# Decoder cross attention rebuilt by key tiles, in four 32-row groups of heads

**Trace summary.** How to read it: one execution, slowest core, us unless ns; L and a number is a source line. 1 busy time by engine, 2 the same in 40 slices (tenths; PEclk the granted TensorE clock), 3 DMA queues, 4 the chain that set the end, 5 groups by cost and what they waited for, 6 DMA issues and landing times. The chain is left out here.

```text
span 5179.7 us, 194750 instructions
## 1 busy us (share of the span) xinstructions
PE 4545.6 (88%) x72650; PEld 2608.3 (50%) x72650; DVE 3820.0 (74%) x8367; ACT 3149.7 (61%) x5798; POOL 1301.1 (25%) x2275
## 2 busy tenths in 40 slices
PE   2648999999999999999999999998778664999968
PEld 0224555555555555555555555554333352666646
DVE  5538888888888898888888988996233353777732
ACT  0325787877777777777777877876344212444422
POOL 0553332332332332323323323320221110000000
PEclk9668999999999999999999999999899867999978
DMA  4341111111111111111111111110332103000012
GB/s 97 114 117 48 41 45 45 44 47 44 39 47 48 41 47 42 45 49 41 42 47 42 47 47 39 45 42 17 103 98 85 49 4 91 25 23 15 13 28 71
DMA packets 198674, 260.94 MB, mean 50 GB/s; under 512 B 116647, under 2 KB 155927, under 8 KB 197752
## 3 DMA queue, kind: packets, MB, share of 16 engines
q0 software_dynamic: 91136, 145.97, 11.0%
q1 hardware_dynamic: 106744, 103.53, 7.3%
HBM read 187.53 MB, written 61.49 MB: 48 GB/s over the span
## 5 line engine op out<-in xcount | busy, mean ns | idle before, releaser
L624 DVE CUSTOM_DVE_ANT_0 a_ps<-a_ps,strip 121x722 f32<-121x722 f32 (+1 forms) x3072 | 2744.9, 932 | 355.1 <-PE a_ps L675 240.8
L764 ACT ACTIVATE probs<-b_ps 121x482 f32<-121x482 f32 (+3 forms) x4608 | 2472.8, 571 | 692.9 <-PE b_ps L693 393.3
L690 PE MATMUL b_ps<-queries,keys 111*32 111x482 bf16 (+3 forms) x18432 | 1802.9, 368 | 44.7 <-PE o_ps L704 39.6
L675 PE MATMUL a_ps<-keys,queries 108*32 108x361 bf16 (+1 forms) x24576 | 1542.8, 322 | 57.2 <-DMA v_in<-d_v 30.8
L704 PE MATMUL o_ps<-probs,values 121*32 121x361 f32 x12288 | 1226.1, 467 | 0.4 <-ACT probs L764 0.4
L675 PEld LDWEIGHTS a_ps<-keys,queries 108*32 108x32 bf16 (+1 forms) x24576 | 577.1, 96 | 638.1 <-DVE tops L624 367.1
L690 PEld LDWEIGHTS b_ps<-queries,keys 111*32 111x32 bf16 (+1 forms) x18432 | 553.8, 96 | 511.4 <-ACT probs L764 275.2
L693 PE MATMUL b_ps<-band,ident 96*32 96x284 bf16 (+43 forms) x8704 | 655.2, 247 | 3.3 <-issue 3.0
L507 POOL DMA_DIRECT2D queries<-d_qp x384 | 223.7, 583 | 1246.0 <-PEq L734 1204.9
L704 PEld LDWEIGHTS o_ps<-probs,values 121*32 121x32 f32 x12288 | 381.3, 111 | 165.8 <-ACT probs L764 1.0
L624 DVE DVE_READ_ACCUMULATOR2_ANT tops<- 121x1 f32 (+1 forms) x3072 | 432.7, 141 | 1.5 <-issue 1.5
(11 more groups left out here) (238 smaller groups left out, 3375.7 us busy)
## 6 DMA issues: line engine op xcount, KB each, us to landing
band<-d_band POOLq DMA_DIRECT2D x128, 213.0 KB, 3.0
queries<-d_qp POOLq DMA_DIRECT2D x384, 67.7 KB, 2.6
keys<-d_kp POOLq DMA_DIRECT2D x384, 67.7 KB, 2.8
strip<-in_line POOLq DMA_DIRECT2D x48, 328.0 KB, 3.9
keys<-d_step POOLq DMA_DIRECT2D x128, 101.5 KB, 3.2
x_bias<-in_cross_line SPq DMA_DIRECT2D x4, 2256.2 KB
d_att<-result SPq DMA_DIRECT2D x512, 11.3 KB
d_shift<-turned SPq DMA_DIRECT2D x384, 2.2 KB
```

Of the source, the lines that this page charges most:

```text
L624: nc.vector.tensor_tensor_reduce(out=block_ps, in0=block_ps, in1=strip[i][0:rows, x0:x0 + HALF].rearrange("p (c x) -> p c x", c=2), scale= ...
L675: last = nc.tensor.matmul(a_ps[p:p + w, 2 * half + c, 0:KC], queries[j][0:A_ROWS, KT * t + p:KT * t + p + w], keys[j][0:A_ROWS, HALF * hal ...
L690: last = nc.tensor.matmul(b_ps[p:p + w, c, 0:QL[c]], keys[j][0:ROWS, KT * t + p:KT * t + p + w], queries[j][0:ROWS, QS[c]:QS[c] + QL[c]], ...
L764: nc.scalar.activation(probs[0:rows, t % 2, QS[c]:QS[c] + QL[c]], b_ps[0:rows, c, 0:QL[c]], ACT.Exp).then_inc(exp_out, 1)
```

**Old kernel.**

- time, median of 3: 5171.63 us (5165.06 to 5173.05)
- the profiled execution: own time, span: 5181.35 us, 5179.7 us
- TensorE busy: 4545.6 us (88%)
- VectorE busy: 3820.0 us (74%)
- ScalarE busy: 3149.7 us (61%)
- GpSimd busy: 1301.1 us (25%)
- 4240 to 4340 us: TensorE, VectorE, ScalarE busy: 17.93, 10.80, 4.74 us of 100
- 4440 to 4800 us: TensorE, VectorE, ScalarE busy: 355.23, 264.58, 155.47 us of 360
- granted clock, 4440 to 4800 us: 0.99

**Task.**

```python
cb = _rel_bias(dec_rel_cross, Tt, Ts)       # by clipped distance: constant where key - query >= 127
# in _mha, for q of the target and k, v of the memory, hd = 8:
scores = jnp.einsum('bhqd,bhkd->bhqk', q, k) / jnp.sqrt(hd)
scores = scores + bias[None]
attn = jax.nn.softmax(scores, axis=-1)
out = jnp.einsum('bhqk,bhkd->bhqd', attn, v)
```

**Change tried.** The cross attention is rebuilt. The unit is now a tile of 121 keys for all 16 heads of a batch, which lie in four groups of four heads, each group on 32 rows of TensorE. The scores are computed twice. `maximum` computes them with the queries across the partitions, 482 columns of one head in each group at a time, and VectorE takes only their maximum (with the bias added in the first 482 columns, where it varies; the constant edge is subtracted from it). This runs 14 tiles ahead. `scores` computes them with the keys across the partitions; bias (tiles 0 and 1 only) and minus the maximum are added by further fp32r matmuls, each number in two pieces. The scores of a tile come in two halves of two groups, and each half waits for its own exponential of the tile before. ScalarE writes the probabilities ready for the product with the values, which carry a column of ones for each pair of heads, so that the sum comes with the product. `context_phase` writes the values in that layout, 136 instead of 128 wide. Loops are unrolled.

```diff
-        vc, vl = (sb(f"c_{n}", [KT, NC, 4, D], fp32) for n in ("vc", "vl"))
+        vc, vl = sb("c_vc", [KT, NC, 4, H // 2, PAIR], fp32), sb("c_vl", [KT, NC, 4, D], fp32)
...
+XSLOTS = 3
+PAIR = 2 * HD + 1
+GROUPS = 4
+GHEADS = H // GROUPS
+X0, XC = 482, 481
+AHEAD = NT + 2
+LAG = 3
+BANKS = 3
...
+        s_ps = ctx.enter_context(nc.psum_tensor("x_s_ps", [128, GROUPS, 512], fp32))
+        m_ps = ctx.enter_context(nc.psum_tensor("x_m_ps", [128, BANKS, 512], fp32))
         o_ps = ctx.enter_context(nc.psum_tensor("x_o_ps", [128, 512], fp32))
...
         @block.sync
+            sp.dma_start(edge[:, :], m.inputs["cross_edge"].to_broadcast([128, H])).then_inc(const_in, 16)
+            sp.dma_start(masks[:, :, :], m.inputs["cross_masks"].rearrange("p (k h) -> p k h", k=2)).then_inc(const_in, 16)
+            load(0)
+            for k in range(GHEADS):
+                src = bass.AP(m.inputs["cross_line"].tensor, k * Q * (X0 + Q) + Q - 1, [[X0 + Q - 1, Q], [GHEADS * Q * (X0 + Q), GROUPS], [1, X0]])
+                sp.dma_start(bias[:, k:H:GHEADS, :], src).then_inc(bias_in[k], 16)
+            load(1)
+            for t in range(2):
+                src = bass.AP(m.inputs["cross_turn"].tensor, (1 - t) * KT + KT - 1, [[TURNS - 1, KT], [KT * TURNS, H], [1, Q]])
+                sp.dma_start(bias_t[:, t, :, :], src).then_inc(turn_in, 16)
+            load_values(0)
+            sp.dma_start(sel[:, :, :, :], m.inputs["cross_sel"].rearrange("p (k e c) -> p k e c", k=2, e=4)).then_inc(sel_in, 16)
...
         @block.tensor
+            def maximum(v, t, groups):
+                k, c = t // 3, t % 3
...
+                lo, w = (0, X0) if c == 0 else (X0 + XC * (c - 1), XC)
+                for g in groups:
+                    bank = next_bank(place(v, t, g))
+                    nc.tensor.matmul(m_ps[0:Q, bank, 0:w], qs[v % XSLOTS][32 * g:32 * g + 32, k, :], keys[v % XSLOTS][32 * g:32 * g + 32, lo:lo + w], start=True, stop=True).then_inc(full, 1)
...
+            def scores(b, t, half):
+                j, n, rows = b % XSLOTS, NT * b + t, rows_of(t)
+                groups = range(2 * half, 2 * half + 2)
+                if t == 0:
+                    pe.wait_ge(shifted, b + 1)
+                if n:
+                    pe.wait_ge(exp_out, 2 * n - 1 + half)
+                if t < 2:
...
+                    for piece in (bias_h, bias_l):
+                        for g in groups:
+                            nc.tensor.matmul(s_ps[0:rows, g, 0:GHEADS * Q], unit[0:KT, 0:rows].bitcast(fp32r),
+                                             piece[:, t, GHEADS * g:GHEADS * g + GHEADS, :].rearrange("p h x -> p (h x)").bitcast(fp32r),
+                                             start=piece is bias_h, stop=False, skip_group_check=True)
+                for g in groups:
+                    nc.tensor.matmul(s_ps[0:rows, g, 0:GHEADS * Q], keys[j][32 * g:32 * g + 32, KT * t:KT * t + rows],
+                                     qs[j][32 * g:32 * g + 32, :, :].rearrange("p h x -> p (h x)"), start=t >= 2, stop=False, skip_group_check=True)
+                for g in groups:
+                    last = nc.tensor.matmul(s_ps[0:rows, g, 0:GHEADS * Q], ones[32 * g:32 * g + 8, 0:rows].bitcast(fp32r),
+                                            shift[b % 2][32 * g:32 * g + 8, :, :].rearrange("p h x -> p (h x)").bitcast(fp32r), start=False, stop=True, skip_group_check=True)
+                last.then_inc(scored, 1)
+
+            def multiply(b, t):
+                n, rows = NT * b + t, rows_of(t)
+                pe.wait_ge(exp_out, 2 * n + 2)
...
+                for r in range(2):
+                    for i in range(4):
+                        p = 4 * r + i
+                        last = nc.tensor.matmul(o_ps[32 * i:32 * i + PAIR, 2 * Q * r:2 * Q * r + 2 * Q], vals[b % 2][0:rows, t, PAIR * p:PAIR * p + PAIR],
+                                                probs[n % 2][0:rows, p // 2, 2 * Q * (p % 2):2 * Q * (p % 2) + 2 * Q], start=(t == 0 and r == 0), stop=(t == NT - 1), skip_group_check=True)
+                last.then_inc(multiplied, 1)
+
+            pe.wait_ge(sel_in, 16)
+            pe.wait_ge(filled, 3)
+            for n in range(AHEAD):
+                maximum(n // NT, n % NT, range(GROUPS))
+                if n == NT:
+                    specials(1)
+            for n in range(B * NT):
+                ahead = n + AHEAD
+                v, t = ahead // NT, ahead % NT
+                scores(n // NT, n % NT, 0)
+                if v < B:
+                    maximum(v, t, range(2))
+                scores(n // NT, n % NT, 1)
+                if n:
+                    multiply((n - 1) // NT, (n - 1) % NT)
+                if v < B:
+                    maximum(v, t, range(2, GROUPS))
+                if t == 0:
+                    specials(v)
...
         @block.scalar
+            for n in range(B * NT):
+                rows = rows_of(n % NT)
+                if n >= 2:
+                    act.wait_ge(multiplied, n - 1)
+                for i in range(2):
+                    act.wait_ge(scored, 2 * n + i + 1)
+                    nc.scalar.activation(probs[n % 2][0:rows, 2 * i:2 * i + 2, :], s_ps[0:rows, 2 * i:2 * i + 2, 0:GHEADS * Q], ACT.Exp).then_inc(exp_out, 1)
+                if n % NT == 1 and n > NT:
+                    copy_result(n // NT - 1)
...
         @block.vector
+            def maximum(v, t):
+                k, c = t // 3, t % 3
+                for g in range(GROUPS):
+                    h, n = GHEADS * g + k, place(v, t, g)
...
+                    dve.wait_ge(full, n + 1)
+                    if c == 0:
+                        nc.vector.tensor_tensor_reduce(out=m_ps[0:Q, n % BANKS, 0:X0], in0=m_ps[0:Q, n % BANKS, 0:X0], in1=bias[:, h, :], scale=1.0, scalar=-3e38,
+                                                       op0=ALU.add, op1=ALU.max, accum_out=tops[v % 2][:, h, 0:1]).then_inc(emptied, 1)
+                    else:
+                        nc.vector.tensor_reduce(tops[v % 2][:, h, c:c + 1], m_ps[0:Q, n % BANKS, 0:XC], AX.X, ALU.max).then_inc(emptied, 1)
```

More of the change, by code:

```diff
@@ L44 @@
 G0 = STRIP0 + KT - 1
-DTS = dict(fp32=mybir.dt.float32, bf16=mybir.dt.bfloat16)
+DTS = dict(fp32=mybir.dt.float32, bf16=mybir.dt.bfloat16, fp32r=mybir.dt.float32r)
 class Mem:
@@ L932, in keys_values @@
                     full = w // KT
[L933 to L936, removed]
+                    dst = (lambda rows, t, many: v[0:rows, c, t:t + many, :, 0:2 * HD]) if v is vc else (
+                        lambda rows, t, many: v[0:rows, c, t:t + many, :].rearrange("p t (g x) -> p t g x", g=H // 2))
+                    for rows, t, many in [(KT, 0, full)] + ([(w - KT * full, full, 1)] if w % KT else []):
+                        last = nc.scalar.activation(dst(rows, t, many), v_ps[0:rows, D * t:D * (t + many)].rearrange("p (t g x) -> p t g x", t=many, g=H // 2), ACT.Copy)
                     last.then_inc(v_out, 1)
@@ L1256, in target_cross_phase @@
         sem = lambda name: nc.alloc_semaphore(f"x_{name}")
[L1257 to L1267, removed]
@@ L1279, in target_cross_phase @@
-        block = ctx.enter_context(nc.Block())
[L1281 to L1287, removed]
+        keys = [sb(f"keys{j}", [128, T]) for j in range(XSLOTS)]
+        qs = [sb(f"qs{j}", [128, GHEADS, Q]) for j in range(XSLOTS)]
+        vals = [sb(f"vals{j}", [KT, NT, H // 2 * PAIR]) for j in range(2)]
@@ new lines, in target_cross_phase @@
+        probs = [sb(f"probs{j}", [KT, GROUPS, GHEADS * Q]) for j in range(2)]
+        bias = sb("bias", [Q, H, X0])
+        bias_t = sb("bias_t", [KT, 2, H, Q])
+        bias_h, bias_l = sb("bias_h", [KT, 2, H, Q]), sb("bias_l", [KT, 2, H, Q])
+        edge = sb("edge", [128, H])
+        masks = sb("masks", [128, 2, GHEADS])
+        sel = sb("sel", [128, 2, 4, 128])
+        unit, ones = sb("unit", [128, 128]), sb("ones", [128, KT])
+        tops = [sb(f"tops{i}", [Q, H, 3]) for i in range(2)]
@@ new lines, in target_cross_phase @@
+        (const_in, sel_in, turn_in, turn_low, turn_high, turn_ready, biased, dve_biased, filled, masked, full, emptied, topped, split_step, shifted,
+         scored, exp_out, multiplied, copied, inverted, scaled, att_out) = (sem(n) for n in (
+             "const_in", "sel_in", "turn_in", "turn_low", "turn_high", "turn_ready", "biased", "dve_biased", "filled", "masked", "full", "emptied", "topped", "split_step", "shifted",
+             "scored", "exp_out", "multiplied", "copied", "inverted", "scaled", "att_out"))
@@ new lines, in target_cross_phase, with place, place_turn @@
+        bias_in = [sem(f"bias_in{k}") for k in range(GHEADS)]
+        loaded = [sem(f"loaded{j}") for j in range(XSLOTS)]
+        v_loaded = [sem(f"v_loaded{j}") for j in range(2)]
+        block = ctx.enter_context(nc.Block())
+        def place(v, t, g):
+            before = GROUPS * (NT * min(v, B) + (t if v < B else 0)) + g
+            turns = max(0, min(v + (t >= 1), B + 1) - 1)
```

(171 more changed lines are left out.)

101 lines of the change are left out of this document (35 added, 66 removed).

**Outcome.** Faster: a run takes 2.8% less time than it did.

The kernel takes 5023.11 us (median of 4, 5016.4 to 5026.71) against 5170.56 us before (median of 4): a ratio of 0.9715, 95% interval 0.9698 to 0.9732, so 147 us less. The forecast was 4,883 us, 288 us less.

What follows compares the result with a forecast made beforehand. TensorE was taken to limit the cross attention: loads 62, maxima ahead 37, 82 tiles 262, last 14 tiles 34, end 5 make 400 us instead of 688, so the kernel takes 4,883 us, between 4,790 and 5,020.

Steps and rivals of the forecast that it cites:

- the sign: Whole kernel: predicted faster with chance 0.93, same 0.01, slower 0.06.
- I take 3.2 us per tile: Cross attention: time per key tile, from near 2.7 us of TensorE work plus losses from halves and three maximum banks.
- 82 full tiles 262: Cross attention: the 82 tiles scored while maxima also run were to take 262 us, at 3.2 us each.
- the last 14 tiles 34: Cross attention: the last 14 tiles were to take 34 us, with 5 us more for the end.
- 14 tiles of maxima ahead 37 us: Start of the cross attention: 14 tiles of maxima computed ahead were to take 37 us; VectorE needs 2.6 us per tile.
- Loads 62 us: Start of the cross attention: loads were to take 62 us, with less bias but more constants ahead of the first matmul.
- VectorE and ScalarE per operation: Cross attention: add-and-maximum 0.71 us, plain maximum 0.55, exponential about 0.85; per tile VectorE 2.6 us, ScalarE 1.7, hidden.
- The context stage "under 5 us": Context stage: the extra value column and its stores were to add under 5 us.
- Row groups one behind the other, 5,300 us: Cross attention rival: row groups do not overlap, 96 tiles and loads make 820 us, the kernel 5,300 us; chance 6%.
- the 0.7 of that sum: In the rival without row-group overlap: shifts take 0.7 us per tile, beside 6.4 for scores and maxima and 0.8 for products.

**Why the prediction was wrong.**

The main cause of the measured outcome: scores and maxima on 32 of TensorE's 128 rows let four groups of heads run in it at once. With the same matmuls on all 128 rows the kernel took 5334.0 us, with groups 5023.1, before the rebuild 5170.6. The forecast had this mechanism and the sign right. What it missed is the size, 147 us against 288, because a batch of twelve key tiles takes 54.1 us and not 38.4.

- **"I take 3.2 us per tile", "82 full tiles 262", "the last 14 tiles 34".** This step failed: 301 us with the end, measured 432 (376 for the 82 tiles, 56 for the last 14 and the end). Five things stand behind it; they overlap in part, so their prices do not add up exactly.
  - *Three PSUM banks for the maxima of four groups.* The forecast named this loss and put it, with the halves, at 0.5 us on 2.7. A middle tile (neither the first two nor the last two of a batch) took 3.66 us. The matmul of group 1's maximum waits for the bank of the tile before's group 2, and the scores and products behind it in the queue wait too: VectorE started on that bank at 4564.07 and was done at 4564.73, the held matmul started at 4564.79, with the second half of the scores 0.01 us behind it. With the maxima of one group left out, so that every group has its own bank, a tile took 2.67 us, the kernel 4932.1 us and the stage 444.4 us instead of 532.0; what four groups would take with a bank each was not measured. VectorE reading a quarter of each maximum brought only 3.28 us a tile and 4980.0 us, because the matmul that filled the bank has itself just ended. Issuing the held maximum one place later brought 3.58 us a tile and 5008.1 us: the products waited instead. The Trainium skill says of this ("TensorEngine Tiling (Array Packing)", Gotcha 1: PSUM Pressure) that row tiles write to different PSUM banks and so raise the pressure on them; the trace agrees, with VectorE waiting 90.2 us for these matmuls and their weight loads 42.7 us for VectorE.
  - *The bias matmuls.* The diff shows eight of them on 121 rows in key tiles 0 and 1 of every batch, and the sum has no term for them. They part the maxima of two groups from the scores of the other two, which otherwise run side by side. Those tiles took 6.53 and 6.16 us; without these matmuls the stage took 487.0 us, 45 us less, and the kernel 4967.8 us. By themselves they are an estimated 23 us (128 of them, started 0.18 us apart).
  - *The copy of a batch's result.* The first products of a batch waited up to 1.4 us for ScalarE to copy the batch before out of PSUM, 9.9 us in all. The sum has no term for it.
  - *The end of a batch.* The turned maxima and the eight small matmuls that add up a product (16 instructions, 2.03 us) stand in TensorE's queue, and one interval takes 7.4 us in five of the eight batches. The sum had nothing for it. No run took it out; it fell to 5.65 us where one group's maxima were left out, still 3.0 us above a tile of that run.
  - *The clock at both ends.* The granted clock was 0.50 until 4389.5 us, and the first two tiles took 10.36 and 8.68 us instead of 6.53 and 6.16. In the profiled execution it was 0.50 again from 4758.1 to 4778.6 us, in the last batch: tiles without maxima took 3.44 to 3.72 us there and 2.11 to 2.59 behind it, at 1.00. The forecast had 2.4 for these.
- **"14 tiles of maxima ahead 37 us".** Measured 54. The forecast took VectorE's pace, 2.6 us a tile. VectorE needs that (2.45 us for four), but two things kept it waiting. The granted clock is 0.50 for the whole stretch, and a maximum's matmul instruction lasts 1.0 to 1.1 us instead of 0.56; and the three banks hold here too. How the 17 us divide is not shown: with VectorE reading a quarter of each maximum, still at 0.50, the stretch took 47.2 us, and on 128 rows at a clock of 1.00, 46.6. Keeping TensorE busy during the loads did not help (5017.8 us): the clock was 1.00 at the first maximum and 0.50 from 2.6 us after it.
- **"Loads 62 us".** Measured 46, 16 us better, mostly for fewer bytes: until the first matmul 8.4 MB moved at 181 GB/s, where before it was 12.0 MB at 169 GB/s, and 62 us at that rate would be 10.5 MB.
- **VectorE and ScalarE per operation.** The add-and-maximum was right, 678 ns for 0.71 us. The plain maximum was not: 654 ns for 0.55 us. The forecast scaled 1,658 ns for 1,444 columns by columns alone, but 481 columns take 654 ns and 121 take 280, so about 0.15 us of an operation do not shrink with them (an estimate from these three). VectorE's 2.45 us for four is not the limit of a tile, so this cost nothing there. Exponentials took 838 ns (0.85), and ScalarE is hidden, as it waits 316.9 us for TensorE.
- **The context stage "under 5 us".** Nothing can be seen of it: the cross attention began at 4266.4 us, before at 4267.9, and over all runs at 4256.9 to 4267.5.
- **Row groups one behind the other, 5,300 us.** Rightly the small chance, and a good price: with all rows in every score and maximum matmul a tile took 7.81 us (the forecast adds up 7.9) and the kernel 5334.0 us. The shifts in both sums, fp32r matmuls, stood on no row of the trace before; on 128 rows, where nothing ran beside them, they took 0.37 us a half, which makes the 0.7 of that sum.

**What to carry to other kernels.**

When more matmuls run at once than a ring has banks, write down for each one which earlier result its bank held and when that was finished; one held matmul stops everything behind it in TensorE's queue, and moving it one place back only chooses who waits. When pricing row groups, list every matmul on all rows in the loop: nothing ran beside them here, and they also part the matmuls that would have run together. Price the first and last tile of a batch apart from the middle ones. A busy TensorE is no proof of use here: it was busy for 328.6 of 340 us in the middle of the stage while a tile took 3.66 us, as one row group at work counts as busy. And compare the changed stage as well as the whole time: without the bias matmuls the kernel was 55 us faster, but the stage only 45.

**What the runs showed of the hardware.**

- In the look-ahead (the 14 tiles whose maxima are computed before the first scores) the granted clock went with the kind of matmuls. TensorE was busy for 54.55 of 55.6 us, nearly all on 32-row matmuls that overlap, at a clock of 0.50 (1.2 GHz). The same columns on 128 rows, one behind the other, had 1.00 (2.4 GHz) for all of 44.8 us and finished sooner, 47.7 us against 55.6 from the first maximum to the first scores. Whether the rows or the overlap makes the difference was not separated. The Trainium skill ("TensorE: Matmul & The Clock Gate", What's actually happening) says that the throttled clock is the default and that activity releases it. The trace of the 128-row matmuls agrees: 0.50 while TensorE waited for the loads, 1.00 from 2.9 us behind their first. The 32-row maxima did not release it, though TensorE was busy, and here the measurement decides. In the middle of the stage (4400 to 4740 us), where scores, maxima and 121-row products share the array, the clock was 0.99.
- Matmuls of different row groups start 0.006 to 0.007 us apart. An fp32 matmul is two instructions, and the first of a score starts ahead of the second of a maximum that was issued earlier, in another row group (4563.00 against 4563.48 in a middle tile).
